# Graph layer with edge messages: a step's gathers wait for edge products three steps back

### What is the reference?

```python
ea = edge_attr @ w_e + b_e                       # (E, 256)
msg = relu(x[src] + ea)                          # rows of x gathered by edge
agg = segment_sum(msg, dst, num_segments=N)
t = x + agg
h_local = bn1(relu(t @ w1 + b1) @ w2 + b2 + x)
# attention over groups of 32 nodes, 4 heads
h_attn = bn2(attention(x) @ out_w.T + out_b + x)
out = h_local + h_attn
out = out + (relu(out @ m_w1 + m_b1) @ m_w2 + m_b2)
return layernorm(x + bn3(out))
```

### What was edited?

From pair 80 (`XB_PAIR`) on, the wait for the slot of each pair is replaced by one wait per turn, at its first pair: for the report of the edge products three turns before. Pair q belongs to turn q/2, and `s_prod` is d + 1 once the products of turn d are done, so the gathers of turn T start after the products of turn T - 3. Those products wait for the seeds of their turn, so both slots are free by then. Nothing else changes.

```diff
                 if q == XB_PAIR:
                     for n in range(2):
                         pool.wait_ge(s_xbst[n], 16 * (XB // 2))
-                if q >= NX:
+                if NX <= q < XB_PAIR:
                     pool.wait_ge(s_seed, q - NX + 1)
+                if q >= XB_PAIR and q % 2 == 0:
+
+                    pool.wait_ge(s_prod, q // 2 - 2)
                 for n in range(2):
                     at = 2 * q + n
                     pool.indirect_dma_start(
```

### What does the profiler show before the change?

How to read it: one execution, slowest core, us unless ns; L and a number is a source line. 1 busy time by engine, 2 the same in 40 slices (tenths; PEclk the granted TensorE clock), 3 DMA queues, 4 the chain that set the end, 5 groups by cost and what they waited for, 6 DMA issues and landing times.

```text
span 1366.9 us, 22939 instructions
## 1 busy us (share of the span) xinstructions
PE 1286.2 (94%) x8410; PEld 1046.0 (77%) x8410; DVE 860.6 (63%) x1689; ACT 797.7 (58%) x1697; POOL 981.6 (72%) x1032
## 2 busy tenths in 40 slices
PE   4878999999999999999999999999999999999997
PEld 3767778787777778777777777777877777777786
DVE  3764766666666566666665666666576666657662
ACT  2454555666665665666666666665666666566652
POOL 7777776777777777777777777777777777777710
PEclk6898999999999999999999999999999999999999
DMA  9776775554555555465555545555555555554511
GB/s 337 233 236 213 235 240 156 171 151 143 170 176 174 166 168 148 148 174 175 167 175 167 149 148 174 175 167 176 158 149 154 176 175 165 175 151 145 151 59 47
DMA packets 109650, 232.93 MB, mean 170 GB/s; under 512 B 21984, under 2 KB 46816, under 8 KB 109536
## 3 DMA queue, kind: packets, MB, share of 16 engines
q0 software_dynamic: 49152, 134.28, 34.5%
q1 hardware_dynamic: 58944, 93.87, 20.2%
q10 hardware_dynamic: 1440, 3.29, 0.6%
HBM read 206.19 MB, written 25.17 MB: 169 GB/s over the span
## 4 chain that ended last, share of the span: by engine, by line
PE 84%; DVE 10%; ACT 3%; DMA 2%; issue 1%; DVEq 1%; SPq 0%; ACTq 0%
PE both L674 23%; PE bank L724 20%; PE bank L674 17%; PE bank L709 16%; DVE onehot L545 4%; DVE ml L533 3%; PE bank L801 2%; PE bank L733 2%; PE both L854 2%; ACT mh L337 2%; DVE aggT L563 1%; DMA aggT<-in_xT_dram 1%; DVE xrow L541 1%; PE bank L701 1%; DVEq L552 0%
## 5 line engine op out<-in xcount | busy, mean ns | idle before, releaser
L304 POOL DMA_INDIRECT xg<-xb_dram,srcs x864 | 820.2, 949 | 266.9 <-issue 240.8
L533 DVE SCALAR_TENSOR_TENSOR ml<-bank,mh 128x512 fp32r<-128x512 f32 x512 | 329.7, 686 | 296.8 <-ACT mh L337 294.6
L337 ACT ACTIVATE mh<-bank 128x512 fp32r<-128x512 f32 x512 | 278.1, 596 | 298.3 <-PE bank L709 297.9
L724 PE MATMUL bank<-mh,onehot 128*128 128x256 f32 x1024 | 269.1, 300 | 54.0 <-DVE onehot L545 53.9
L333 ACT COPY bank<-xg 128x512 f32<-128x512 f32 x512 | 290.8, 601 | 42.2 <-DVE ml L533 24.9
L709 PE MATMUL bank<-we,ea 64*128 64x256 f32 x2048 | 290.5, 402 | 0.0
L724 PEld LDWEIGHTS bank<-mh,onehot 128*128 128x128 f32 x1024 | 199.2, 194 | 99.0 <-DVE onehot L545 79.5
L724 PE MATMUL bank<-ml,onehot 128*128 128x256 f32 x1024 | 255.7, 287 | 0.0
L709 PEld LDWEIGHTS bank<-we,ea 64*128 64x128 f32 x2048 | 177.8, 187 | 74.4 <-issue 28.5
L304 POOL DMA_INDIRECT xg<-in_x_dram,srcs x160 | 160.4, 1003 | 56.3 <-issue 43.6
L724 PEld LDWEIGHTS bank<-ml,onehot 128*128 128x128 f32 x1024 | 199.8, 195 | 0.0
(11 more groups left out here) (106 smaller groups left out, 1394.7 us busy)
## 6 DMA issues: line engine op xcount, KB each, us to landing
ea<-in_ea_dram SPq DMA_DIRECT2D x128, 256.0 KB, 4.0
xg<-xb_dram,srcs POOLq DMA_INDIRECT x864, 2.8
xT<-in_xT_dram SPq DMA_DIRECT2D x32, 256.0 KB, 3.3
aggT<-in_xT_dram SPq DMA_DIRECT2D x32, 256.0 KB, 4.9
xrow<-in_x_dram SPq DMA_DIRECT2D x16, 512.0 KB, 5.9
xb_dram<-xrow SPq DMA_DIRECT2D x16, 512.0 KB, 3.4
oT_dram<-oT SPq DMA_DIRECT2D x32, 256.0 KB, 2.6
xn<-in_x_dram SPq DMA_DIRECT2D x32, 256.0 KB, 5.3
```

Source lines behind the costliest of these rows:

```text
L304: pool.indirect_dma_start(xg[:, q % NX, n * C:(n + 1) * C], None, t["x"] if q < XB_PAIR else k.xb_dram[:, :], bass.IndirectOffsetOnAxis(k. ...
L337: nc.scalar.activation(mh[:, q % NM, :], EA[q % 4][:, :], ACT.Relu).then_inc(s_mh, 1)
L533: nc.vector.scalar_tensor_tensor(ml[:, q % NM, :], EA[q % 4][:, :], 0.0, mh[:, q % NM, :].bitcast(fp32), ALU.max, ALU.subtract).then_inc(s ...
L724: ins = nc.tensor.matmul(G[:, 0:C], onehot[:, n % 2, tile, :], half[:, q % NM, two * C:(two + 1) * C], start=tile == 0 and half is mh, sto ...
```

### How fast was the old version?

| what | value |
|---|---|
| time, median of 3 (lowest to highest) | 1369.72 us (1369.35 to 1370.18) |
| profiled execution: its own time / its span | 1368.65 us / 1366.9 us |
| TensorE (PE) busy | 1286.2 us, 94% of the span |
| GpSimd (POOL) busy | 981.6 us, 72% |
| VectorE (DVE) busy | 860.6 us, 63% |
| ScalarE (ACT) busy | 797.7 us, 58% |
| mean granted TensorE clock | 0.981 |
| chain that ended last, by engine | PE 84%, DVE 10%, ACT 3%, DMA 2% |

### What was predicted before the run?

The prediction took TensorE's own order to set the end, with GpSimd at nearly the same pace. The path would lose next to nothing, perhaps 1 us from varying landings, giving 1370.7 us, range 1368.5 to 1382.

### Faster or slower?

Run time stayed within half a per cent, up by 0.34%.

The changed kernel takes 1372.99 us, the kernel before 1369.56 us (medians of 39 executions each; 1366.11 to 1382.58 against 1362.57 to 1371.21). The ratio is 1.0034, 95% interval 1.0023 to 1.0046, that is 3.1 to 6.3 us: a small loss, beyond the measurement's noise. (The two medians by themselves differ by 3.4 us; the ratio is the figure with an interval, and 1.0034 is 4.7 us.) The profiled execution took 1376.65 us, its span is 1374.9 us against 1366.9.

What follows compares the result with a forecast made beforehand.

Steps and rivals of the forecast that it cites:

- No more work, only less lead: GpSimd's gathers from pair 80: lead is removed, not work; four gathers take 5.0 us in a turn of about 5.02.
- The size of the lead that is left: A turn's second seed: about half a microsecond late, absorbed by the activation's 0.96 us wait for products.
- Every landing at 2.8 us: A turn's fourth gather lands 2.8 us after its start; varying landings cost the path perhaps 1 us in all.
- GpSimd without a reserve, the strongest way to slower: Late releases on GpSimd stay, half a microsecond in each of 27 blocks: 13.5 us, 1383 us; slower by over 0.2%: 0.35.

### Why was the prediction right, and where it was thin?

The forecast was a time almost unchanged, 1370.7 us in a range of 1368.5 to 1382, with within 0.2% the likeliest case. It is 1373.0 us, inside the range, but the ratio of 1.0034 lies on the slower side of 0.2%, which had been given 0.35.

**The main cause of the loss.** From pair 80 on, every turn's gathers wait for products three turns back, and so the gathers' lead over the seeds that use them is held near 6 us from block to block (5.4 to 6.9; 5.6 us at turn 252, where it was 14.6 us). In each block the fourth gather of one turn is issued beside two stores and four loads of 256 KB each, and lands 5.1 us after its issue in the median, 6.2 at most, instead of 2.8. With so little lead its seed is up to 2.7 us late, and the activation, the VectorE work and the one-hot sums behind it have only 1.7 us to spare. Eleven blocks were longer by 0.1 to 2.1 us, 6.6 us in all in the profiled execution. A second profiled execution of the changed kernel, on another chip, has seven such blocks and 4.2 us. In each of the two, 1.6 us of this are TensorE's clock, which was 1.2 GHz for 3.4 us just behind one of these waits; the rest is the seeds' lateness itself. All 18 shifts stand behind a landing of that one gather after 5.1 us or more. The lead was then given back alone: with products four turns back it is 10.6 us, and the ratio to the kernel before was 1.0000. With one wait at pair 80 and the slot waits after it, it is 8.0 us, and the ratios on two chips were 0.9991 and 1.0001, beside 1.0020 for the changed kernel on the second of them, with late landings still there (5.5 us at most in the trace that tells them). What decides is the time from the fourth gather's issue to its seed: 4.3 to 4.4 us in the changed kernel where the seed does not wait, 5.6 us and more with the one wait, 8.0 us and more with products four turns back.

**No more work, only less lead: right.** Busy times of all engines stay within 0.4%, apart from 1% of ScalarE's. The argument that gathers are merely issued later, 5.0 us of GpSimd's time in a turn of 5.02, was the right frame.

**The size of the lead that is left: nearly right.** It was worked out that a turn's second seed would come half a microsecond late and that an idle 0.96 us behind it would absorb that. In the changed kernel from pair 80 on a seed waits for a gather 127 times in 216 turns, for 0.9 us in the mean, and all but the longest of these waits, some 1.7 us and more at one place of a block, are absorbed.

**Every landing at 2.8 us: the term that was too small.** The prediction took the median landing for every gather and put all that varies at perhaps 1 us in the whole kernel, without a row for it. That the time still fell into the range owes more to the width that the rival below gave it than to this sum. The landing is not spread evenly: it is long at one place of every block, and that place feeds a seed with an activation of a turn on the chain behind it. The term measured 6.6 us in the profiled execution, 1.6 of them by the clock, of which the prediction has no word, and 4.7 us by the ratio of the timed ones. The trace of the kernel before could have warned of it: it shows the same two stores and four loads, issued within 4.1 us, and the 23 gathers beside them whose landing it tells landed 3.5 to 5.9 us after their issue, with a lead of 14.6 us and more to hide it.

**GpSimd without a reserve, the strongest way to slower: the right mechanism, too large.** It gave half a microsecond for each of 27 blocks, 13.5 us, and so 1383 us, just over the end of the stated range. What was lost was permanent, as it said, but only when the late landing exceeded what the work behind it had to spare: 0.24 us in the mean of a block. That GpSimd has no reserve agrees with two runs. With two gathers in 32 left out, the same wait cost nothing (0.9998), though the lead was then also larger (6.9 us) and the late landings milder. With one wait of 23.7 us at pair 80 and only slot waits later, the chain lost 10.2 us, part of it with TensorE's clock at 1.2 GHz (1.4 us in one turn's one-hot sums alone), and won nothing back in 1,050 us. And an idle stretch by itself is no loss: with one wait of 13.3 us there, as long as the changed kernel's first, and slot waits after it, the time was that of the kernel before (0.9991 and 1.0001).

Two things stay open. One is which transfers make the landing late. With two of the six moved elsewhere, 3 landings of 26 took over 5 us, where 13 and 16 did, and the chain lost 1.1 and 2.6 us on two chips, the second with 1.6 us of TensorE's clock in it. But by the times that kernel had the ratios 1.0005 and 1.0020, the second no better than the changed kernel beside it. The other is how much of the loss of the timed executions is TensorE's clock and how much is the seeds' lateness.

Why the lead settles at 5.6 us, and not at the 8.0 us that one wait of 13.3 us leaves, can be read from the trace. In the first turns behind the idle stretch, from 238 to 275 us, GpSimd waits for products five more times, 3.7 us in all, which is 3.7 - 5 x 0.3 = 2.2 us beyond the usual gap:

```profile
POOL xg L307 <- PE bank L712: 3.7, 5, 1.1
```

The chain is not late at all until the block at turn 60, so these 2.2 us are taken by the order of the releases within a block, and not by a late chain that makes the next release late.

### What carries over to other kernels?

A prefetcher's lead is spent before it is missed: shortening it costs nothing until it falls under the worst landing at a place that feeds the chain, so compare the lead with the landing of that very transfer, beside the loads and stores issued with it, and not with the median. Where the engine that fetches and the engine that computes have the same pace, what is lost beyond the lead goes to the end and is not won back. Look at TensorE's granted clock beside every new wait of TensorE as well: here a wait longer by 0.5 us cost 2.1 us in one block, as the clock fell behind it. One step more of distance in the wait brought the time back (ratio 1.0000); moving bulk transfers away from the fetches made long landings rarer, but did not do away with them.

### What did the runs show of the hardware?

A gather of 128 rows landed 2.8 to 3.4 us after its issue in the median of each profiled execution, taken over the gathers whose landing its trace tells, but 5.1 us in the median, and 6.2 at most, at the one place of a block where the changed kernel issued it within some 3.5 us of two stores and four loads of 256 KB each (5.0 and 6.3 us in its second profiled execution, 5.3 and 6.9 for the gather at that place with products four turns back); with two of the loads elsewhere the median was 4.2 and 4.4 us in two runs, and the most still 5.9 us.

TensorE's granted clock fell to 1.2 GHz for 3.4 us behind 3 of the 22 late seeds. Each time it had waited 1.8 to 1.9 us for a one-hot matrix until about 1 us before; behind waits of 2.3 us at 1118.80 of the changed kernel's trace, and of 1.27 us in the blocks of the kernel before, it stayed at 2.4 GHz. A fall cost 1.6 us.

The Trainium skill, in DMA: Bandwidth & Descriptors, Queues, rings and completion order, says that each DMA engine serves its queues in turn, a packet at a time. The longer landings beside loads of another queue agree with that (5.1 us against 2.8), though no run here shows the order of the packets.

GpSimd's pace in gathers was not quite the same everywhere: 1.254 us from one to the next in the median in the first profiled executions of the kernel before and of the changed kernel, 1.251 us in all nine runs of the experiments. The chain needs 40.01 us for a block of 32 gathers, which is 40.13 us at the one pace and 40.03 us at the other. This alone was not what the change cost: the changed kernel lost 4.2 us of chain at 1.251 us. Whether the slower pace is behind the larger loss of 6.6 us at 1.254 us was not tested.
